# The last row tile's stationary operand in k-tile order, in a fused LoRA and expert FFN kernel

### What does this kernel compute?

```
c   = x @ Wc.T + bias_c + scale[id] * (x @ A[id].T) @ B[id].T      # id: one adapter per batch
g   = softmax over the top 2 of (c @ gate_w.T), zero elsewhere     # 8 experts
y   = c @ base_w.T + base_b + 2 * sum_e g_e * (c @ lora_A[e].T) @ lora_B[e].T
out = x + y
```

### What does the change do?

The split of the gathered rows reads `wc_raw` as it lies and writes both parts in k-tile order: the words that belong to one k-tile become 128 neighbours. TensorE then reads them as it reads every other row tile. To give this one split other addresses, the last pass of the loops of ScalarE and VectorE is written out behind them, in the same order of work.

```diff
+        def ranks_first(ap):
+            return ap.rearrange("p (c k) -> p c k", k=KT)
+
+        def by_k_tile(ap):
+            return ap.rearrange("p (k c) -> p c k", k=KT)
...
-            with act.Fori(0, (KT - 2) // 2) as i:
+            def row_pair_high(n):
                 for h in range(2):
                     for b in range(NB):
-                        g_block_high(2 * i + 2 + h, h, b)
-                    row_tile_high(2 * i + 2 + h, h)
+                        g_block_high(n + h, h, b)
+                    row_tile_high(n + h, h)
+
+            with act.Fori(0, (KT - 4) // 2) as i:
+                row_pair_high(2 * i + 2)
+            for b in range(NB):
+                g_block_high(KT - 2, 0, b)
+            act.wait_ge(s_wcr, 16 * (KT - 2) + 16)
+            split_high(act, by_k_tile(wc_hl[0][:, HI, :]), ranks_first(wc_raw[:])).then_inc(s_chi, 1)
+            for b in range(NB):
+                g_block_high(KT - 1, 1, b)
+            row_tile_high(KT - 1, 1)
...
-            with dve.Fori(0, (KT - 2) // 2) as i:
+            def bias_and_g_low(n, h):
+                bias_terms(n, late, EARLY * KT + len(late) * (n + 2))
+                for b in range(NB):
+                    g_block_low(n + 2, h, b)
+
+            with dve.Fori(0, (KT - 4) // 2) as i:
                 for h in range(2):
-                    n = 2 * i + h
-                    bias_terms(n, late, EARLY * KT + len(late) * (n + 2))
-                    for b in range(NB):
-                        g_block_low(n + 2, h, b)
-                    row_tile_low(n + 2, h)
+                    bias_and_g_low(2 * i + h, h)
+                    row_tile_low(2 * i + h + 2, h)
+            bias_and_g_low(KT - 4, 0)
+            dve.wait_ge(s_chi, KT - 1)
+            split_low(dve, by_k_tile(wc_hl[0][:, LO, :]), ranks_first(wc_raw[:]),
+                      by_k_tile(wc_hl[0][:, HI, :])).then_inc(s_clo, 1)
+            bias_and_g_low(KT - 3, 1)
+            row_tile_low(KT - 1, 1)
...
-            row_tile(KT, 0, lambda a, k: wc_hl[0][:, a, k:D:KT], after_block)
+            row_tile(KT, 0, lambda a, k: wc_hl[0][:, a, k * P:(k + 1) * P], after_block)
```

### What did one profiled run look like?

The page is one execution under the profiler, slowest core; times in us unless marked ns, Lnnn a source line. Parts: engine busy times, 40 slices in busy tenths (PEclk is TensorE's granted clock), DMA queues, the critical chain, the costliest instruction groups (busy, mean ns, idle before and its releaser), DMA issues.

```text
span 371.6 us, 5757 instructions
## 1 busy us (share of the span) xinstructions
PE 362.7 (98%) x2030; PEld 360.9 (97%) x2030; DVE 164.9 (44%) x474; ACT 67.6 (18%) x151; POOL 18.4 (5%) x37
## 2 busy tenths in 40 slices
PE   5899999999999999999999999999999999999996
PEld 5899999999999999999999999999999999999996
DVE  2996955234514243343433533444335343453333
ACT  3755122212222201021011010210101101101010
POOL 1001050000040000000000000000000000000000
PEclk9999999999999999999999999999999999999999
DMA  7761341041103060423413324144042242331311
GB/s 219 249 215 56 92 134 61 0 169 56 41 16 115 0 196 14 174 81 108 169 58 135 105 88 169 56 137 148 21 183 82 98 169 80 113 134 59 115 56 56
DMA packets 15773, 39.31 MB, mean 106 GB/s; under 512 B 2067, under 2 KB 7315, under 8 KB 15764
## 3 DMA queue, kind: packets, MB, share of 16 engines
q1 hardware_dynamic: 15764, 39.20, 30.7%
HBM read 29.39 MB, written 10.10 MB: 106 GB/s over the span
## 4 chain that ended last, share of the span: by engine, by line
PE 96%; DMA 2%; SPq 1%; DVE 1%; ACT 0%; issue 0%
PE ps L652 56%; PE ps L613 25%; PE ps L602 6%; PE ps L674 6%; PE ps L668 2%; DMA wf_raw<-wf 2%; PE ps L692 0%; SPq L205 0%; DVE o_sb L570 0%; PE ps L629 0%; PE ps L683 0%; SPq L200 0%; DVE wf_hl L188 0%; DVE wc_hl L188 0%; ACT wc_hl L185 0%
## 5 line engine op out<-in xcount | busy, mean ns | idle before, releaser
L652 PE MATMUL ps<-g,x 128*128 128x384 f32 (+1 forms) x1152 | 219.7, 343 | 0.0
L652 PEld LDWEIGHTS ps<-g,x 128*128 128x128 f32 x1152 | 204.6, 188 | 1.1
L613 PE MATMUL ps<-wf_hl,wc_hl 128*128 128x388 f32 (+1 forms) x504 | 94.2, 348 | 0.0
L613 PEld LDWEIGHTS ps<-wf_hl,wc_hl 128*128 128x128 f32 x504 | 94.0, 210 | 0.0
L188 DVE TENSOR_TENSOR lw_hl<-ps,lw_hl 128x128 fp32r<-128x128 f32 x16 | 4.7, 292 | 65.8 <-ACT lw_hl L185 65.8
L602 PE MATMUL ps<-wf_hl,wc_hl 128*128 128x388 f32 (+1 forms) x144 | 27.5, 354 | 5.8 <-ACT wf_hl L185 4.4
L602 PEld LDWEIGHTS ps<-wf_hl,wc_hl 128*128 128x128 f32 x144 | 26.9, 199 | 6.1 <-ACT wf_hl L185 4.4
L441 DVE SCALAR_TENSOR_TENSOR bsum<-wf_hl,bc,bsum 128x388 f32<-128x388 f32 (+1 forms) x48 | 27.7, 623 | 1.0 <-DVE bsum L441 0.9
L188 DVE TENSOR_TENSOR g<-ps,g 128x388 f32 (+3 forms) x24 | 12.8, 555 | 32.1 <-ACT g L185 32.1
L570 DVE TENSOR_TENSOR o_sb<-ps,o_sb 128x384 f32<-128x384 f32 (+1 forms) x48 | 24.1, 513 | 2.2 <-PE ps L674 1.0
L674 PE MATMUL ps<-wc_hl,lw_hl 128*128 128x384 f32 (+1 forms) x144 | 25.0, 318 | 0.0
(11 more groups left out here) (50 smaller groups left out, 132.6 us busy)
## 6 DMA issues: line engine op xcount, KB each, us to landing
x_raw<-xT SPq DMA_DIRECT2D x16, 512.0 KB, 4.2
o_sb<-xr SPq DMA_DIRECT2D x16, 512.0 KB, 3.3
out<-o_sb SPq DMA_DIRECT2D x14, 512.0 KB, 2.7
wf_raw<-wf SPq DMA_DIRECT2D x7, 580.0 KB, 5.4
wc_raw<-wc SPq DMA_DIRECT2D x6, 512.0 KB, 3.3
c_st<-p_dram SPq DMA_DIRECT2D x21, 72.5 KB, 2.2
p_dram<-p_hl SPq DMA_DIRECT2D x2, 580.0 KB, 4.4
wf_raw<-wc SPq DMA_DIRECT2D x8, 128.0 KB, 3.9
```

The lines of the kernel that those rows point to most:

```text
L613: ins = pe.matmul(out_block(odd, b), stationary(a, k), wf_moving[b][:, m, k, :], start=(k == 0 and n == 0), stop=(k == KT - 1 and n == 2))
L652: ins = pe.matmul(sums(h, b), x[h][:, a, k, :], g[:, m, k, lo:hi], start=(k == 0 and n == 0), stop=False, skip_group_check=True)
```

### How fast was the old version?

| what | before |
|---|---|
| time, median of 3 runs | 373.27 us |
| the other two runs | 373.07, 1258.13 us |
| span of the profiled execution | 371.6 us |
| granted TensorE clock, mean | 1.000 |
| PE busy | 362.7 us (98%) |
| PE weight loads busy | 360.9 us (97%) |
| DVE busy | 164.9 us (44%) |
| ACT busy | 67.6 us (18%) |
| POOL busy | 18.4 us (5%) |
| chain of waits, share of PE | 96% |

### What happened to the run time?

New time over old: 0.9874, so faster.

The kernel after takes 368.37 us (median of four runs, 368.09 to 368.64), the kernel before 373.17 us beside it: a ratio of 0.9874, 95% interval 0.9862 to 0.9886. One of the four runs of the kernel before took 1258.13 us; the ratio leaves it out, and the median of the other three is 373.07 us. The change thus took off 4.7 to 4.8 us or 1.3%, within 2%.

What follows compares the result with a forecast made beforehand. TensorE, busy 98% of the span, was taken as the bound, paced by weight loads in the last row tile. 5.86 + 5.86 + 5.80 - 3 x 4.24 = 4.8 us; 373.27 - 4.8 = 368.5 us, range 367.6 to 369.6 us.

Steps and rivals of the forecast that it cites:

- The 373.27 us: Whole kernel: the time before the change from which 4.8 us was taken to reach the likeliest 368.5 us.
- Its argument that straight-line code is not what slows the last tile: Last row tile: the straight-line block behind it does 30 matmuls of 408 columns in 5.50 us, 183 ns each.
- The strongest way to end slower: Split on ScalarE and VectorE: scattered writes stretch it to 18 us, TensorE waits 5.8 us, kernel 374.3 us.
- The 12 us: Split on ScalarE and VectorE: it may grow from 2.3 to 12 us before TensorE notices; less was expected.
- the weight load sets the pace: Last row tile on TensorE: a strided load takes 340 ns, against 192 ns in the tile before it.
- The 192 ns: Row tile just before the last: one weight load of neighbouring words, set against 340 ns at stride eight.

### Why was the prediction right, and what it left unseen?

**Main cause, as measured.** The kernel became 4.8 us faster (373.17 to 368.37) because TensorE reads the last row tile's stationary operand as neighbouring words, so a weight load takes 188 ns in place of 343 and the 72 matmuls follow each other every 177 ns in place of 244. With only TensorE's read put back to the stride of eight words, and the rest of the change kept, the kernel took 372.88 us against 373.15 us before the change, no difference beyond the noise (ratio 0.9998, interval 0.9989 to 1.0008). With only the scattered writes of the split put back to plain ones it took 368.42 us.

**What bounds the stretch.** The prediction said that TensorE runs the last tile without a wait, so that a faster pace there is worth its full length. That held: the three pieces of the chain of waits became 1.61, 1.62 and 1.56 us shorter, 4.79 in all, and stage B kept its 243.5 us.

**The size.** It took the ordinary pace from the six tiles ahead in the same piece of the chain: (82.10 - 5.86) / 432 = 176.5 ns, or 4.24 us a block. The last tile's blocks then took 4.24 us each, and the sum of 4.8 us was the measured one; 368.5 us was forecast and 368.37 measured. The pace was thus compared at the same block sizes (two of 388 columns and one of 384 in a tile), at one clock (1.000 granted, the 2.4 GHz level) and from the same kind of buffer, within a single trace. The 373.27 us that it started from was a median with a run of 1258.13 us in it; the other three runs, one of them later, have a median of 373.07 us, which would have moved the forecast by 0.2 us. Its argument that straight-line code is not what slows the last tile misread one row: the 30 matmuls behind it are 24 of 408 columns and 6 of 384, and not 30 of 408. The argument held: after the change the last tile is still straight-line code, and it runs at the ordinary pace.

**The work behind.** It said that the bias row, the split of `p` and the loads of `c` would move forward with the blocks that release them. The split of the last block of `p` now ends on VectorE at 123.95 us instead of 129.25, and the loads of `c` are issued at 124.02 instead of 129.32. The first block of stage B starts at 122.83 us instead of 128.13 (0.5 us of these 5.3 is the earlier start of the row tiles) and takes 5.47 us (5.50 before). Nothing in the trace makes TensorE wait there.

**The price on the other engines.** It allowed the split to grow from 2.3 to 12 us before TensorE notices, and expected less. The split grew to 4.1 us and ended 8.2 us ahead of the last tile. The strongest way to end slower, splits of 18 us, was far off. The 12 us counted only the wait for the split itself. Behind the split VectorE adds up the bias terms and GpSimd splits their sum, which TensorE needs for the bias row behind block 0. GpSimd finished 8.95 us ahead of that row before the change and 5.8 us ahead of it after. With the row coming 1.61 us earlier, the split could have grown to 2.27 + 8.95 - 1.61 = 9.6 us and not to 12. That is an estimate from these rows; no run stretched the split so far. It also took the number of instructions that run as unchanged. The profile counts 5,757 before and 5,706 after, while TensorE, VectorE and ScalarE kept their 2,030, 474 and 151. With the stride alone put back the kernel still ran 5,706 and took 372.88 us, so the missing 51 gained nothing.

**What it did not see.** It wrote that the weight load sets the pace, and set a load of 340 ns beside one of 192. For the strided tile that holds, but the load does not set the ordinary pace, and the difference of the loads is not the price. With a stride of three words a load took 253 ns, 65 more than with neighbours, and a block 4.28 us against 4.24. From neighbours to stride eight the load grew by 155 ns and the pace by 67. The forecast was spared this since it took its price from the blocks and not from the loads. The 192 ns was also a mean that held a few strided loads; the ordinary load is 188 ns. And it took the stride itself for the cause, where the size of the stride decides: strides of two and three words cost nothing (368.06 and 368.25 us), a stride of four nearly as much as eight (372.58 and 373.17 us). The loads go with the number of 16-byte groups that the 128 words lie in; a cost that grows with the step up to four words and then levels off would fit them as well.

The Trainium skill, SBUF — State Buffer, in its note on SBUF cachelines under "Door 1: The DMA port swizzle", says that SBUF is organised in lines of 16 bytes, of which at least two accesses to one line are needed for full bandwidth. The runs agree at stride two (two words to a group, 195 ns) and at four (one word, 332 ns). The note goes on that one can stride for free up to four float32 words; read as a stride of four, the measurement differs, as that stride costs 58 ns a matmul. Stride three goes beyond the note's first rule: two in three of its groups hold a single word, and still it cost no time here, since the longer load stayed hidden.

What stays open: what sets the ordinary pace of 177 ns, which of the two readings of the load is right, whether the moving operand has the same limit, and how much of a long load is hidden under matmuls of fewer columns. No run tried these.

### What carries over to other kernels?

Price a slow operand by the pace, that is, by a block of the chain divided by its matmuls, beside the same shape with an ordinary operand, and never by the difference of load times. A float32 stationary operand may be read at a stride of up to three words for nothing here, under matmuls of 384 or 388 columns. At four and eight words each of these matmuls pays 58 to 67 ns, which came to 4.8 us over 72 matmuls at stride eight and 28.3 us over 432 more. If another engine writes that operand anyway and has time ahead of its use, let it do the reordering: here that took 1.8 us on two engines, and TensorE still had 8.2 us before it read the operand. Follow what stands behind that engine too: the bias row, fed by the work behind the split, had only 5.8 us left.

### What did the runs show of the hardware?

- A weight load of 128 float32 words per partition took 188, 195, 253, 332 and 343 ns at strides of 1, 2, 3, 4 and 8 words. Between 64 and 128 groups of 16 bytes it grows by some 2.1 ns a group on average ((332 - 195) / 64), from 64 to 96 by 1.8 and from 96 to 128 by 2.5. That is an estimate from these strides alone.
- A load up to 253 ns is hidden at the ordinary pace of 177 to 178 ns (matmuls of 384 and 388 columns); at 332 and 343 ns the pace is 235 and 244. Both slow cases lie 97 to 99 ns under the duration of the load, as if that much of a load overlapped the next one; at 253 ns this would give 156, below the ordinary pace, which fits. No run measured the overlap by itself.
- Writes 128 words apart slowed the copy of 128x1024 on ScalarE from 1.05 to 2.05 us, and the subtraction on VectorE, which also reads one operand scattered, from 1.22 to 2.03 us. Neither slowed TensorE: the kernel with plain writes took 368.42 us, that with scattered ones 368.37.
